# Moving the last residual addition, layer norm and store into the second layer's feed-forward batches

### What is the reference?

```python
x = L0_attn_q                                            # 4096 tokens x 256
x = layernorm(x + attention(x))                          # 16 heads, relative positions
first = x
for l in range(2):                                       # two layers
    x = x + local_attention(shift(x)) @ wo[l]            # windows of 128
    h = layernorm_affine(shift(x))
    a, g = split(h @ w1[l] + b1[l])
    x = x + (a * gelu(g)) @ w2[l] + b2[l]                # feed-forward
return layernorm(first + x)                              # <- what the change moves
```

### What was edited?

The loop over the layers is written out in all engines, so that the second layer can have batches of its own. In these, batch b also finishes batch b - 1: it adds `first_norm` into a buffer of its own (`end_sum`, four tiles, in the space of `sim`), counts, makes the parameters, normalises in place, and SyncE stores the four tiles. The last batch is finished behind the loop. The statistics and parameters are four tiles wide instead of 32; eight stores of 512 KB take the place of four of 1 MB; the buffer is one, so an addition waits for the store of the batch before.

```diff
+        end_stats = prob_T[:, 0, 0:BATCH * 6].rearrange("p (t s) -> p t s", s=6)
+        end_mean, end_rstd, end_scratch = (prob_T[:, 4 + i, 0:BATCH] for i in range(3))
+        end_sum = sim.rearrange("p a b -> p (a b)")[:, 0:BATCH * E].rearrange("p (b e) -> p b e", e=E)
...
         def batches(eng, l, step):
+            if l == DEPTH - 1:
+                for b in range(2):
+                    step(b, l * BATCHES + b, b, True, b - 1)
+                with eng.Fori(1, BATCHES // 2 - 1) as m:
+                    for par in range(2):
+                        step(m * 2 + par, l * BATCHES + m * 2 + par, par, True, m * 2 + (par - 1))
+                step(BATCHES - 2, l * BATCHES + BATCHES - 2, 0, True, BATCHES - 3)
+                step(BATCHES - 1, l * BATCHES + BATCHES - 1, 1, False, BATCHES - 2)
+                return
...
-            QUARTER = TILES // 4
-            for i in range(4):
-                sp.wait_ge(S.end_normed, (i + 1) * QUARTER)
...
+            for i in range(BATCHES):
+                sp.wait_ge(S.end_normed, i + 1)
+                sp.dma_start(out.rearrange("(t p) e -> p t e", p=P)[:, i * BATCH:(i + 1) * BATCH, :],
+                             end_sum[:]).then_inc(S.stored, 16)
...
+            def end_power(b):
+                layernorm_params(None, pool, end_stats, end_mean[:], end_rstd[:], end_scratch[:], expo, S.end_step,
+                                 b * 8)
+
+            def batch(b, g, par, more, past):
+                if more:
+                    take_half(b + 1, g + 1)
+                if past is not None and not (isinstance(past, int) and past < 0):
+                    end_power(past)
...
-            with dve.Fori(0, DEPTH) as l:
+            for l in range(DEPTH):
...
+            def end_add(b):
+                dve.wait_ge(S.batch_done, (DEPTH - 1) * BATCHES + b + 2)
+                whole = tokens[:, bass.ds(b * BATCH, BATCH), :]
+                if not isinstance(b, int) or b > 0:
+                    dve.wait_ge(S.stored, b * 16)
+                dve.tensor_tensor(end_sum[:], whole, rot[:, bass.ds(b * BATCH, BATCH), :], ALU.add
+                                  ).then_inc(S.end_added, 1)
+
+            def end_count(b):
+                dve.wait_ge(S.end_added, b + 1)
+                for i in range(BATCH):
+                    ins = dve.bn_stats(end_stats[:, i, :], end_sum[:, i, :])
+                ins.then_inc(S.end_counted, 1)
+
+            def end_params(b):
+                dve.wait_ge(S.end_counted, b + 1)
+                layernorm_params(dve, None, end_stats, end_mean[:], end_rstd[:], end_scratch[:], expo, S.end_step,
+                                 b * 8)
+
+            def end_norm(b):
+                dve.wait_ge(S.end_step, b * 8 + 8)
+                for i in range(BATCH):
+                    ins = dve.tensor_scalar(end_sum[:, i, :], end_sum[:, i, :], end_mean[:, i:i + 1], end_rstd[:, i:i + 1],
+                                            ALU.subtract, ALU.mult)
+                ins.then_inc(S.end_normed, 1)
+
+            def batch(b, g, par, more, past):
+                ending = past is not None and not (isinstance(past, int) and past < 0)
+                if isinstance(past, int) and past == 0:
+                    dve.wait_ge(S.first_in, 16)
...
+                    if ending and i < 2:
+                        (end_add, end_count)[i](past)
                     if more and i == 2:
                         count_batch(g + 1)
                     if more and i == 3:
                         norm_batch(g + 1)
+                    if ending and i >= HT - 2:
+                        (end_params, end_norm)[i - (HT - 2)](past)
...
-            with dve.Fori(0, TILES) as t:
-                tile = tokens[:, bass.ds(t, 1), :]
-                dve.tensor_tensor(tile, tile, rot[:, bass.ds(t, 1), :], ALU.add).then_inc(S.end_added, 1)
-                dve.wait_ge(S.end_added, t + 1)
-                dve.bn_stats(end_stats[:, bass.ds(t, 1), :], tokens[:, bass.ds(t, 1), :]).then_inc(S.end_counted, 1)
...
+            for finish in (end_add, end_count, end_params, end_norm):
+                finish(BATCHES - 1)
```

More of the change, by code:

```diff
@@ L1018, in local_layers @@
         one = sb("one", [P, 1, 1])
-        end_stats = prob_T[:, 0:3, :].rearrange("p a b -> p (a b)")[:, 0:TILES * 6].rearrange(
-            "p (t s) -> p t s", s=6)
-        end_mean, end_rstd, end_scratch = (prob_T[:, 4 + i, 0:TILES] for i in range(3))
+        end_stats = prob_T[:, 0, 0:BATCH * 6].rearrange("p (t s) -> p t s", s=6)
+        end_mean, end_rstd, end_scratch = (prob_T[:, 4 + i, 0:BATCH] for i in range(3))
+        end_sum = sim.rearrange("p a b -> p (a b)")[:, 0:BATCH * E].rearrange("p (b e) -> p b e", e=E)
         fixed_in = sem("fixed_in")
@@ L1061, in batches @@
         def batches(eng, l, step):
+            if l == DEPTH - 1:
[7 more added lines that the diff above has]
+                return
             with eng.Fori(0, BATCHES // 2 - 1) as m:
                 for par in range(2):
-                    step(m * 2 + par, l * BATCHES + m * 2 + par, par, True)
-            step(BATCHES - 2, l * BATCHES + BATCHES - 2, 0, True)
-            step(BATCHES - 1, l * BATCHES + BATCHES - 1, 1, False)
+                    step(m * 2 + par, l * BATCHES + m * 2 + par, par, True, None)
+            step(BATCHES - 2, l * BATCHES + BATCHES - 2, 0, True, None)
+            step(BATCHES - 1, l * BATCHES + BATCHES - 1, 1, False, None)
         @block.sync
@@ L1075, in _ @@
             sp.dma_start(rot[:, 0:RING, :], tables[:, 0:RING, :]).then_inc(fixed_in, 16)
-            with sp.Fori(0, DEPTH) as l:
+            for l in range(DEPTH):
                 sp.wait_ge(S.win_done, l * LAYER + 1)
@@ L1102, in _ @@
             sp.dma_start(rot[:], first_norm).then_inc(S.first_in, 16)
-            QUARTER = TILES // 4
-            for i in range(4):
-                sp.wait_ge(S.end_normed, (i + 1) * QUARTER)
-                sp.dma_start(out.rearrange("(t p) e -> p t e", p=P)[:, i * QUARTER:(i + 1) * QUARTER, :],
-                             tokens[:, i * QUARTER:(i + 1) * QUARTER, :]).then_inc(S.stored, 16)
-            sp.wait_ge(S.stored, 64)
+            for i in range(BATCHES):
+                sp.wait_ge(S.end_normed, i + 1)
+                sp.dma_start(out.rearrange("(t p) e -> p t e", p=P)[:, i * BATCH:(i + 1) * BATCH, :],
+                             end_sum[:]).then_inc(S.stored, 16)
+            sp.wait_ge(S.stored, 16 * BATCHES)
         FFN_DMAS = 9 * 16
@@ L1152, in take_half @@
                 layernorm_params(None, pool, stats, mean[:], rstd[:], scratch[:], expo, S.step, g * 8)
+            def end_power(b):
[6 more added lines that the diff above has]
+                    end_power(past)
             load_tables()
-            with pool.Fori(0, DEPTH) as l:
+            for l in range(DEPTH):
                 pool.wait_ge(S.batch_done, l * BATCHES + 1)
@@ L1161, in _ @@
                 take_half(0, l * BATCHES)
-                batches(pool, l, lambda b, g, par, more: take_half(b + 1, g + 1) if more else None)
-            layernorm_params(None, pool, end_stats, end_mean, end_rstd, end_scratch, expo, S.end_step, 0)
+                batches(pool, l, batch)
+            end_power(BATCHES - 1)
         @block.tensor
@@ L1318, in go_down @@
                 mm.then_inc(S.down_ready, 1)
-            def batch(b, g, par, more):
+            def batch(b, g, par, more, past):
                 for i in range(HT):
@@ L1332, in _ @@
             pe.wait_ge(set_up, SET_UP)
-            with pe.Fori(0, DEPTH) as l:
+            for l in range(DEPTH):
                 pe.wait_ge(attn_w_in, l * 48 + 48)
@@ L1432, in _ @@
             act.wait_ge(set_up, SET_UP)
-            with act.Fori(0, DEPTH) as l:
+            for l in range(DEPTH):
                 act.preload_act_table(ACT.Exp)
@@ L1628, in _ @@
                 batches(dve, l, batch)
-            dve.wait_ge(S.batch_done, DEPTH * BATCHES + 1)
-            dve.wait_ge(S.first_in, 16)
-            with dve.Fori(0, TILES) as t:
-                tile = tokens[:, bass.ds(t, 1), :]
-                dve.tensor_tensor(tile, tile, rot[:, bass.ds(t, 1), :], ALU.add).then_inc(S.end_added, 1)
-                dve.wait_ge(S.end_added, t + 1)
-                dve.bn_stats(end_stats[:, bass.ds(t, 1), :], tokens[:, bass.ds(t, 1), :]).then_inc(S.end_counted, 1)
[L1636 to L1640, removed]
+            for finish in (end_add, end_count, end_params, end_norm):
+                finish(BATCHES - 1)
 def build(nc, ins, out):
```

### Where does the old version spend its time?

One profiled execution on the slowest core, in us unless ns is written; L12 is line 12 of the kernel. 1 busy time (PEld: TensorE's weight loads), 2 busy tenths in 40 slices (PEclk: granted clock), 3 DMA queues, 4 the chain that ended last, 5 costly groups with the idle time before them and its releaser, 6 DMA issues. The chain is left out here.

```text
span 5781.8 us, 113252 instructions
## 1 busy us (share of the span) xinstructions
PE 5294.7 (92%) x33984; PEld 2681.2 (46%) x33984; DVE 4105.4 (71%) x8598; ACT 3109.6 (54%) x4537; POOL 953.5 (16%) x704
## 2 busy tenths in 40 slices
PE   7499999999999999999999999985999898999895
PEld 3233333333333333333333333332888654888653
DVE  4388888888888888888888888832777433777434
ACT  3256666666666666666666666630555312565310
POOL 0111111111111111111111111101333101333100
PEclk8589999999999999999999999975999899999997
DMA  6511112111111111112111111112000000000000
GB/s 166 141 40 53 48 54 56 48 53 54 50 53 53 48 54 55 48 53 54 50 53 53 47 52 47 52 43 91 1 0 0 16 0 16 1 0 0 30 0 29
DMA packets 203462, 254.49 MB, mean 44 GB/s; under 512 B 71086, under 2 KB 132852, under 8 KB 201588
## 3 DMA queue, kind: packets, MB, share of 16 engines
q1 hardware_dynamic: 199524, 232.98, 14.3%
q0 software_dynamic: 3856, 20.45, 1.3%
HBM read 210.73 MB, written 42.47 MB: 44 GB/s over the span
## 5 line engine op out<-in xcount | busy, mean ns | idle before, releaser
L745 DVE TENSOR_REDUCE group_max<-shared_ps 128x1 f32<-128x512 f32 x4096 | 2684.7, 688 | 586.7 <-PE shared_ps L469 484.2
L622 ACT ACTIVATE probs<-scores 128x1024 f32<-128x1024 f32 x2048 | 2012.3, 1021 | 1052.9 <-PE scores L495 673.7
L469 PE MATMUL shared_ps<-keys,max_queries 96*128 96x512 bf16 x4096 | 1436.1, 385 | 3.2 <-issue 1.7
L495 PE MATMUL scores<-queries,keys 98*128 98x512 bf16 (+3 forms) x4096 | 1218.5, 372 | 86.6 <-ACT probs L622 85.6
L510 PE MATMUL out_ps<-probs,values 128*17 128x512 f32 x8192 | 1089.2, 604 | 0.4 <-ACT probs L622 0.4
L469 PEld LDWEIGHTS shared_ps<-keys,max_queries 96*128 96x128 bf16 x4096 | 396.1, 97 | 1123.5 <-DVE group_max L745 507.9
L215 POOL TENSOR_TENSOR near_window<-near_bias,one_f 128x1536 bf16<-128x1536 f32 x128 | 351.5, 2746 | 2953.7 <-DVE max_parts L739 2305.8
L495 PEld LDWEIGHTS scores<-queries,keys 98*128 98x128 bf16 x4096 | 360.3, 98 | 465.7 <-ACT probs L622 236.9
L1303 PE MATMUL quad<-h_T,w 128*128 128x512 f32 (+1 forms) x768 | 344.3, 599 | 1.9 <-ACT h_T L1417 1.9
L521 PE MATMUL shared_ps<-block_q,block_table 96*128 96x32 bf16 x4096 | 271.5, 233 | 65.2 <-POOL block_q L406 65.2
L521 PEld LDWEIGHTS shared_ps<-block_q,block_table 96*128 96x128 bf16 x4096 | 231.3, 114 | 171.8 <-issue 122.4
(11 more groups left out here) (186 smaller groups left out, 5639.0 us busy)
## 6 DMA issues: line engine op xcount, KB each, us to landing
keys<-k_parts SPq DMA_DIRECT2D x384, 96.0 KB, 2.1
values<-v_wide SPq DMA_DIRECT2D x128, 272.0 KB, 2.7
keys<-k_parts SPq DMA_DIRECT2D x384, 64.0 KB, 2.0
keys<-k_parts SPq DMA_DIRECT2D x128, 132.0 KB, 2.4
q_stack<-part SPq DMA_DIRECT2D x96, 128.0 KB
k_parts<-part SPq DMA_DIRECT2D x96, 128.0 KB
queries<-q_stack SPq DMA_DIRECT2D x128, 96.0 KB, 2.2
max_queries<-q_stack SPq DMA_DIRECT2D x128, 96.0 KB, 2.3
```

What stands on the lines that cost most here:

```text
L469: mm = pe.matmul(bank, max_queries[par][:, t * P:(t + 1) * P], keys[par][0:ROWS, (t + TPC * g) * P:(t + TPC * (g + 1)) * P], start=True, s ...
L495: mm = pe.matmul(out[:, 0:cut], keys[par][:, c * P:(c + 1) * P], queries[par][:, 0:cut], start=True, stop=True)
L622: act.activation(probs[s % 4][:], scores[s % 2][:], ACT.Exp).then_inc(exp_done, 1)
L745: dve.tensor_reduce(group_max[par][:, k:k + 1], bank, AX.X, ALU.max).then_inc(max_read, 1)
```

### How fast was the old version?

| what | value |
|---|---|
| time, median of 3 runs (lowest to highest) | 5776.43 us (5757.44 to 5780.23) |
| the profiled execution's own time, and its span | 5783.44 us, 5781.8 us |
| TensorE matmul busy | 5294.7 us (92%) |
| VectorE busy | 4105.4 us (71%) |
| ScalarE busy | 3109.6 us (54%) |
| GpSimd busy | 953.5 us (16%) |
| mean granted TensorE clock | 0.945 of full speed |

### What did the forecast say?

The 60.9 us with TensorE idle behind the last feed-forward batch were taken to lie wholly on the path that sets the end; 11.7 us would remain, saving 49 us, hence 5727 us (range 5705 to 5748).

### Did it help?

Change in run time: -1.1%.

The kernel took 5714.19 us where the one before took 5778.02 us in the same comparison (medians of 6 runs each); the ratio is 0.9894, with a 95% interval of 0.9869 to 0.992. Timed twice more, on two chips, the ratio was 0.9911 (0.9893 to 0.993) and 0.9898 (0.988 to 0.9916); the medians there are 54.6 and 54.7 us apart. One slow run of the changed kernel, 7166.64 us at a mean granted clock of 0.669, is in its median (5708.66 us without it) and not in the ratio. The profiled execution took 5697.48 us, with a span of 5695.8 us.

The account below looks back on a forecast made before the run.

Parts of the forecast that it names:

- the emptied end: Behind the last feed-forward batch: 60.9 us with TensorE idle shrink to the last batch's share, 11.7 us, saving 49 us.
- The sum of the end: Last batch's addition 1.21, counts 1.41, parameters 1.1, power 1.01, normalisations 2.1, store at most 4.4, hand-overs about 0.5: 11.7 us.
- the moved work fits into VectorE's idle time: Second layer's batches: addition (1.2), counts (1.4), parameters (1.1) fit gaps of some 3 us, normalisation a 9.4 to 9.8 us wait.
- the strongest way to the slower side: Moved work, about 6.8 us a batch, delays TensorE in seven batches (48 us), plus code fetching; about 5805 us; slower: chance 0.03.
- Its other part: Loop over the layers: fetching twice as much code, with stalls at each new stretch, could add some 30 us.
- the moved work leaves the batches as they were: Second layer's other seven batches: their shares move under TensorE, and no matmul should start later.
- two copies of the layer's code change nothing: Loop over the layers, becoming two copies of the code: given nothing either way.

### Why was the prediction right, and what it did not see?

The forecast was 5727 us (5705 to 5748) and faster by over 0.5%; measured were 5714.19 us and a ratio of 0.9894 (0.9869 to 0.992).

**The main cause is the emptied end.** Before, 62.3 us ran behind the last matmul: additions, counts (the statistics of the layer norm) and normalisations of 32 tiles, one after another, and the store. After, it is 11.0 us, one batch's share. That is 51.3 of the 64.1 us by which the two traces differ from the end of the first attention on (the stage ahead of the two layers, whose code the change leaves alone). With the new code but all eight batches finished behind the loop, 75.4 us ran behind the last matmul and the kernel was slower than before (5780.92 against 5770.56 us): the place under TensorE makes the gain. The smaller pieces alone did not, though seven of them there waited 3.0 us each for the store of the one buffer, about 21 of the 75.4 us.

**The sum of the end was nearly right.** The prediction allowed 11.7 us from the last batch's additions to the end, and it took 9.6 us. The store of 512 KB was put at no more than the 4.4 us of the larger one and landed in 2.9 us; the four normalisations, sized from a loop over single tiles (0.54 us each), took 1.38 us in all where 2.1 were reckoned.

**That the moved work fits into VectorE's idle time was right.** VectorE still sits idle 1.99 us behind the moved addition and 1.81 us behind the counts; with both done twice the batches still took 35.0 to 35.1 us, as without. So nothing of the strongest way to the slower side, moved work delaying TensorE in each batch, was seen: the batches became shorter. Its other part, some 30 us for fetching twice the code, was worked out from no row, and no run shows it: with the loop written out and nothing else the kernel took 5767.61 us against 5770.56 us.

**That the moved work leaves the batches as they were was wrong, in the good direction.** The second layer's batches fell from 35.8 to 35.1 us, and its feed-forward took 3.0 us less. GpSimd, in order, raises the previous batch's statistics to a power and only then copies half of the next batch's tokens, and so that copy no longer runs beside VectorE's normalisation, which TensorE waits for. With the two side by side the four normalisations take 2.09 us, apart 1.38 us. Put side by side again in the changed kernel, the second layer's batches went back to 35.8 us; moved apart in the kernel before by one wait, they fell to 35.1 us in both layers and the kernel took 0.9984 (0.9974 to 0.9993) of its time. In the trace, behind a copy that started 0.06 us earlier and took its usual 1.04 us, the first of the four normalisations took 1.12 us and ended 0.15 us behind the copy; the other three took 0.40 us each. The Trainium skill's page "SBUF — State Buffer", section "Who interferes with whom", says that VectorE's tensor_scalar can run in modes that use a port pair shared with GpSimd. In these, by that section of the Trainium skill, the engine that issues first has the pair for its whole instruction and the other blocks. The order and length of the wait in the trace agree; that the normalisation ran in such a mode no trace shows.

**That two copies of the layer's code change nothing is open, and the traces speak against it.** With the loop written out and nothing else, the trace took 1946.1 us from the end of the first attention on, against 1955.2 and 1955.9 us in two traces of the kernel before. The difference sits where a layer goes from its attention windows to its feed-forward: 46.4 and 40.0 us before, 38.4 and 38.5 us with the loop written out, with the mean granted clock there 0.59 and 0.74 against 0.79. In these stretches TensorE waits often (it is busy 22 to 30 us of them), and its clock is at 1.2 GHz part of the time. The times give 0.9995 (0.9985 to 1.0005): 3 us faster, at most 8.7. Nor is the loop's form shown to be the cause: in the kernel before with only GpSimd's copy held back, the loop was still rolled up and the two stretches took 37.9 and 45.7 us. What decides how long the clock stays down was not found.

**Together:** of the 64.1 us, 51.3 are the end and 3.0 the second layer's batches. Another 9.6 lie behind the windows (8.0 and 1.6), less 0.7 lost again in the first layer's feed-forward, which begins with the clock still low, for 4.5 us where it was 2.8. The small rest is no more than the windows differ between traces of one kernel. The remaining 21.9 us between the two profiled spans lie in the first attention, whose code is the same: in the one execution the granted clock falls there twelve times for 3.4 us, in the other never.

So the mechanism was right, and the end and the batches come to 54.3 us where 49 were forecast; in two more comparisons the medians lie 54.6 and 54.7 us apart. In the first they lie 63.8 us apart, and the forecast was 13 us too high. Of these 13 the two terms account for 5 us (2.1 and 3.0). How much of the rest is the clock behind the windows, and how much chance in the number of its falls in the first attention, the runs do not tell. No term of the forecast stood for either, so that the time still lies in the range is for that part luck.

### What carries over to other kernels?

Work that is left at the end when the busiest engine is done costs its full length; here 51.3 us came off the end. Cut such work into the pieces in which its inputs become ready, run each piece in the next stage's idle slots, and size those slots first, from the waits in the timeline. When another engine's instruction is merely put in a different order, look at what it now no longer runs beside: here a 1 us copy on GpSimd had cost 0.7 us in most of the batches, and one wait removed it. And before small gains are read from spans, take apart the stretches that the change can't touch.

### What was not expected of the hardware?

- In the first attention the granted clock fell to 1.2 GHz for 3.4 us at a time, behind no more than two short waits: TensorE had been busy 3.53 of the 4.20 us ahead of a fall, and was busy throughout it. The same place of the program comes every 27.5 us, and most passed with the clock at 2.4 GHz. There were twelve falls in one execution and none in another with the same code there; the first attention took 3826.6 and 3804.7 us.
- VectorE's instruction, not GpSimd's, was the one that paid when the two met and the copy had started 0.06 us earlier: 1.12 us in place of 0.40 us for 128x256, with the copy unchanged at 1.04 us.
- The power on GpSimd takes 1.01 us for 128x4, 0.70 us for 128x2 and 5.43 us for 128x32, so splitting it by batch made the last one 4.4 us shorter.
